# Source one-hots of a graph-attention layer: stored once and loaded, or made anew in every hop

**Trace summary.** One profiled execution on the slowest core, in us unless ns is written; L12 is line 12 of the kernel. 1 busy time (PEld: TensorE's weight loads), 2 busy tenths in 40 slices (PEclk: granted clock), 3 DMA queues, 4 the chain that ended last, 5 costly groups with the idle time before them and its releaser, 6 DMA issues.

```text
span 6545.2 us, 154656 instructions
## 1 busy us (share of the span) xinstructions
PE 4635.4 (71%) x50468; PEld 4302.2 (66%) x50469; DVE 3791.8 (58%) x7589; ACT 437.3 (7%) x1465; POOL 4048.6 (62%) x3707
## 2 busy tenths in 40 slices
PE   3644554451779999996777776777776777776899
PEld 1444443441658888886777776776776677775899
DVE  7776765878885555535555545555544555554211
ACT  0111111111000000000000000000000000001000
POOL 1577776751007777777777776777776777773000
PEclk9655555555999999999999999999999999998999
DMA  3466677650655555544554544455444545553576
GB/s 75 140 196 207 210 211 191 204 180 32 174 167 157 159 159 156 157 142 149 158 157 155 158 151 146 155 158 157 155 155 143 157 154 159 156 156 118 219 271 230
DMA packets 604031, 1069.15 MB, mean 163 GB/s; under 512 B 119906, under 2 KB 428587, under 8 KB 593484
## 3 DMA queue, kind: packets, MB, share of 16 engines
q1 hardware_dynamic: 402952, 424.56, 19.9%
q0 software_dynamic: 131232, 296.59, 16.2%
q10 hardware_dynamic: 69796, 347.36, 16.0%
HBM read 824.70 MB, written 244.61 MB: 163 GB/s over the span
## 4 chain that ended last, share of the span: by engine, by line
PE 41%; DVE 20%; issue 16%; POOL 11%; DMA 7%; DVEq 4%; ACT 1%; POOLq 0%; ACTq 0%; SPq 0%; PEldq 0%; PEld 0%
PE ps L983 24%; POOL U L738 11%; DVE gap L1305 8%; PE ps L1228 6%; PE ps L1003 6%; DVE gap L1294 4%; DMA U<-tab_he,stage 3%; DMA U<-edge_fe 2%; PE ps L1014 2%; DVEq L1294 1%; DVEq L1305 1%; DVE gap L1290 1%; DVE U L1320 1%; DMA U<-tab_f,stage 1%; DVE U L1717 1%
## 5 line engine op out<-in xcount | busy, mean ns | idle before, releaser
L738 POOL DMA_INDIRECT U<-tab_f,stage x2856 | 3085.3, 1080 | 1234.7 <-issue 799.1
L983 PE MATMUL ps<-U,picks 125*128 125x128 bf16 x19584 | 1190.0, 222 | 408.3 <-DVE gap L1305 365.2
L983 PEld LDWEIGHTS ps<-U,picks 125*128 125x128 bf16 x19584 | 1124.3, 99 | 479.2 <-DVE gap L1305 220.1
L1014 PE MATMUL ps<-U 128*125 128x128 f32 x8160 | 1267.6, 288 | 146.9 <-DVE U L1320 144.6
L738 POOL DMA_INDIRECT U<-tab_he,stage x806 | 909.9, 1129 | 447.5 <-issue 234.0
L1014 PEld LDWEIGHTS ps<-U 128*125 128x125 f32 x8160 | 1037.6, 190 | 194.5 <-issue 194.2
L1320 DVE TENSOR_TENSOR U<-U,ex_it 128x512 f32<-128x512 f32 x1020 | 656.5, 644 | 492.9 <-DMA U<-tab_f,stage 391.5
L1272 DVE TENSOR_TENSOR U<-dloc,iota_p 128x500 f32<-128x500 f32 x1225 | 835.1, 682 | 143.8 <-DMA U<-tab_f,stage 98.7
L1116 PE MATMUL ps<-U 125*128 x1632 | 422.4, 440 | 566.6 <-ACT U L870 566.6
L1116 PEld LDWEIGHTS ps<-U 125*128 125x128 f32 x1632 | 363.3, 328 | 626.2 <-issue 626.2
L983 PE MATMUL ps<-split_high,picks 125*128 125x128 bf16 x11016 | 682.4, 219 | 0.0
(11 more groups left out here) (261 smaller groups left out, 3370.0 us busy)
## 6 DMA issues: line engine op xcount, KB each, us to landing
picks<-picks_d ACTq DMA_DIRECT2D x408, 800.0 KB
adj<-gap SPq DMA_DIRECT2D x1408, 64.0 KB
picks_d<-picks SPq DMA_DIRECT2D x102, 800.0 KB, 4.6
edge_fe<-U SPq DMA_DIRECT2D x204, 256.0 KB, 2.8
U<-edge_fe SPq DMA_DIRECT2D x204, 256.0 KB, 2.9
ex_it<-adj SPq DMA_DIRECT2D x30, 1600.0 KB, 6.1
U<-adj SPq DMA_DIRECT2D x30, 1600.0 KB, 6.1
U<-tab_f,stage POOLq DMA_INDIRECT x2856
```

The source lines that it names most:

```text
L738: pool.indirect_dma_start(to[:, k, j, :], None, table, bass.IndirectOffsetOnAxis(ap=stage[:, k, j:j + 1], axis=0)).then_inc(landed[k], 16)
L983: mm = nc.tensor.matmul(bank(7, F), picks[0:BN, t, b, :], split_of(b, b + 1)[0:BN, 0, n, :], start=(b == 0 and n == 0), stop=(b == NB - 1 ...
L1014: mm = nc.tensor.matmul(ps[0:BN, bass.ds(b * F, F)], hot[:, k, j, :], ga[:, k, j, :], start=False, stop=False, skip_group_check=True)
```

**Timings so far.**

- median of 3 runs: 6538.7 us (6536.94 to 6543.59)
- profiled execution: 6547.02 us, span 6545.2 us
- PE busy: 4635.4 us (71%)
- VectorE (DVE) busy: 3791.8 us (58%)
- GpSimd (POOL) busy: 4048.6 us (62%)
- ScalarE (ACT) busy: 437.3 us (7%)
- HBM read, written: 824.70 MB, 244.61 MB

**Task.**

```python
h = _layer_norm(feat, ln1_g, ln1_b)
fh, ft, fe = (h @ W.T for W in (W_head, W_tail, W_ent))     # each (n, 8, 16)
e = leaky_relu(fh[src] * ft[dst], 0.2)
e = einsum('ehd,xhd->eh', e, attn) * log(deg)[dst][:, None] / HD
a = softmax of e over the edges of each dst
f = fe
for _ in range(5):                                           # the hops
    msg = f[src] * a[:, :, None]
    f = 0.85 * segment_sum(msg, dst) + 0.15 * fe
rst = f + feat
out = relu(layer_norm(rst) @ W_ff1.T + b_ff1) @ W_ff2.T + b_ff2 + rst
```

**Patch.** The score pass no longer makes, stores or reloads the one-hots. In each of hops 1 to 4, the scalar engine's queue loads the broadcast row of two-byte source keys (128 edges to 128 partitions) for every half iteration, and VectorE makes the one-hot from it: that of t = 1 in group k = 1, that of t = 0 of the next iteration in group k = 3, each behind the target one-hots and in front of `build_sums`. The first of a hop is made at the end of the hop before. `gather_rows` waits for the making instead of a load.

```diff
-        picks_d = dram("picks_d", (ITERS, ON_PE, P, NB * P), BF16)
...
             def stage_pass(s):
-                with act.Fori(0, ITERS) as r:
-                    for k in range(SLOTS):
-                        act.wait_ge(groups_done, r * SLOTS + (s * GROUPS + k + 1))
-                        stage_group(r, k)
-                        if k % 2 == 0:
-                            t = k // 2
-                            act.dma_start(picks[:, t].rearrange("p b e -> p (b e)"),
-                                          picks_d[bass.ds(r, 1), t].rearrange("o p n -> (o p) n")
-                                          ).then_inc(picks_in[t], 16)
+                for r0, r1 in cut(0, 1, ITERS):
+                    with act.Fori(r0, r1) as r:
+                        for k in range(SLOTS):
+                            act.wait_ge(groups_done, r * SLOTS + (s * GROUPS + k + 1))
+                            stage_group(r, k)
+                            if k == 2 or (k == 0 and r0):
+                                load_src_row(s, r, k // 2)
...
-                for t in range(ON_PE):
-                    act.wait_ge(picks_out[t], 16 * (ITERS + 1))
...
-                pe.wait_ge(picks_in[t], r * 16 + 16 * (picked_before(s) + 1))
+                pe.wait_ge(picks_made[t], r + (picked_before(s) + 2))
...
+            def make_picks(s, r, t):
+
+                dve.wait_ge(src_row_in[t], r * 16 + 16 * (picked_before(s) + 1))
+                by = [P, NB, P // REP, REP]
+                v.tensor_tensor(picks[:, t].rearrange("p b (m q) -> p b m q", q=REP),
+                                src_row[:, t].rearrange("p (m q) -> p m q", q=REP).unsqueeze(1).to_broadcast(by),
+                                node_key[:].unsqueeze(2).to_broadcast(by), ALU.is_equal).then_inc(picks_made[t], 1)
...
                         if k % 2 == 0:
                             weigh_gathered(s, r, k // 2)
+                        if k == 1:
+                            make_picks(s, r, 1)
+                        elif k == SLOTS - 1 and more:
+                            make_picks(s, r + 1, 0)
                         if r0 < BUILD_ITERS and k % 2:
                             build_sums(s, r, k // 2)
...
             def score_groups(r0, r1):
...
-                        if k % 2 == 0:
-                            make_picks(r, k // 2)
...
                 if n < HOPS - 1:
                     split_table(n)
+                    make_picks(n + 1, 0, 0)
```

More of the change, by code:

```diff
@@ L325, in gnn_stack @@
         picks_made = [sem(f"picks_made{t}") for t in range(ON_PE)]
-        picks_out = [sem(f"picks_out{t}") for t in range(ON_PE)]
-        picks_in = [sem(f"picks_in{t}") for t in range(ON_PE)]
         high_ready = sem("high_ready")
@@ L572, in _ @@
             sp.sem_inc(stored[SLOTS - 1], 16)
-            for t in range(ON_PE):
-                sp.sem_inc(picks_out[t], 16)
             sp.wait_ge(table_ready, 1)
@@ L577, in _ @@
             sp.dma_start(rows_of(tab_he[:, F:2 * F]), x_sb).then_inc(table_out, 16)
[L579 to L585, removed]
             for r0, r1 in cut(0, WIN_OUT_AT, FULL_ITERS, ITERS):
@@ L601, in _ @@
                                      ga_wide[:, k, :, F:2 * F]).then_inc(stored[k], 16)
-                        if k % 2:
-                            t = k // 2
[L605 to L608, removed]
             sp.wait_ge(shares_ready, EXP_PARTS)
@@ L800, in stage_group, with load_src_row @@
                 nc.scalar.copy(stage[:, to, :], src_it[:, bass.ds(item_of(r, k, ahead), G)]).then_inc(staged, 1)
+            def load_src_row(s, r, t):
+                act.wait_ge(picks_made[t], r + (picked_before(s) + 1))
+                act.dma_start(src_row[:, t, :], item_src_d[bass.ds(r, 1), t, :].rearrange(
+                    "o e -> (o e)").partition_broadcast(P)).then_inc(src_row_in[t], 16)
             def stage_pass(s):
-                with act.Fori(0, ITERS) as r:
-                    for k in range(SLOTS):
-                        act.wait_ge(groups_done, r * SLOTS + (s * GROUPS + k + 1))
-                        stage_group(r, k)
-                        if k % 2 == 0:
-                            t = k // 2
-                            act.dma_start(picks[:, t].rearrange("p b e -> p (b e)"),
-                                          picks_d[bass.ds(r, 1), t].rearrange("o p n -> (o p) n")
-                                          ).then_inc(picks_in[t], 16)
+                for r0, r1 in cut(0, 1, ITERS):
[5 more added lines that the diff above has]
+                                load_src_row(s, r, k // 2)
             def split_table(n):
@@ L924, in _ @@
                 act.dma_start(rows_of(tab_f)[:, b0:b1], na[:, b0:b1]).then_inc(table_out, 16)
+                load_src_row(s, 0, 0)
                 split_table(s - 1)
-                for t in range(ON_PE):
-                    act.wait_ge(picks_out[t], 16 * (ITERS + 1))
                 stage_pass(s)
@@ L1585, in reduce_scores @@
                                 AX.X, ALU.add).then_inc(scores_done, 1)
[L1587 to L1594, removed]
             def score_groups(r0, r1):
@@ L1616, in _ @@
             dve.wait_ge(srcs_out, 16 * (P // CHUNKS))
+            for t in range(ON_PE):
+                dve.sem_inc(picks_made[t], 1)
             score_groups(0, 1)
```

**Forecast.** It took a TensorE-VectorE ring to bound the hops' window-building iterations, with GpSimd nearly as full and alone the limit in the 28 others. 6539 + 570 (hops) - 15 - 170 gave about 6920 us, 8 in 10 within 6790 to 7050.

**Effect.** The edit cost 9.8% of the run time.

| | before | after |
|---|---|---|
| median | 6537.82 us (4 runs, 6535.87 to 6543.59) | 7182.53 us (4 runs, 7180.55 to 7186.22) |
| ratio to before | 1 | 1.0982, 95% interval [1.0968, 1.0995] |
| span of the profiled execution | 6545.2 us | 7180.7 us |
| first to last making or use of `picks` in hops 1 to 4 | 1951.7 to 5961.0 us | 1828.4 to 6599.4 us |
| mean granted TensorE clock over the span | 0.874 | 0.850 |

What follows compares the result with a forecast made beforehand.

Steps and rivals of the forecast that it cites:

- the direction: Whole kernel: slower with chance 0.96, same 0.01, faster 0.03.
- the ring: Hops 1 to 4, window-building iterations: making one-hots before the sums lengthens the TensorE-VectorE loop 2.8 us each, some 490 us.
- stretched gathers: Hops 1 to 4: longer VectorE work slows GpSimd's gathers, perhaps 20 us where windows are built, some 60 us elsewhere.
- The score pass: Last phase: without 3.6 us of VectorE work and 1.6 MB of stores an iteration, 170 us come back.
- the hop starts: Starts of the hops: picks loads that go away give back perhaps 15 us.
- the floor of the gathers: Score pass: 806 GpSimd gathers at 1.26 us each would be 1016 us, against 1357 us held.
- score pass and loads: Score pass and hop starts together: 170 us and 15 us back, -185 us.
- The other side: Hops and score pass: gathers speed up without 800 KB loads, VectorE's waits absorb the making; about 6350 us, faster chance 0.03.

**Why the prediction was wrong.**

The change cost 645 us, 6538 to 7183; the forecast was 382 us, with 7050 us as its upper bound. The main cause of the cost is the place of the making: it lengthened a ring between TensorE and VectorE, for about 445 us, and TensorE's clock fell because of it, for another 247 us. With the making left out the kernel took 6423 us, 759 us less. The forecast had the direction and the ring right, and left out the clock.

**The ring, right and a little too dear.** The forecast said that the new operation stands in the closed ring of row gather, factors, window products and window sums, and makes it longer by 1.82 us less the 0.51 and 0.35 us that VectorE had waited there: 2.8 us in each of 176 iterations, 490 us. With TensorE's clock held up by filler matmuls the kernel took 6936 us, and with the making left out 6423 us. The 513 us between them are this term together with what stretched gathers cost. By the pace of the iterations that build, 22.18 against 19.65 us, the ring has 2.5 us of it, about 445 us in all: VectorE's operations back to back overlap a little, which the forecast did not count.

**TensorE's clock, missing from the sum: the main error.** The forecast took the length of the row gather as it was before, 4.4 us. The chain through the ring was lengthened by an operation of VectorE during which TensorE has nothing to do, so TensorE's idle time ahead of each row gather went from about 1.2 to 2.4 us in hops 2 to 4, and from 0.4 to 1.6 us or more in hop 1. In the second gather of an iteration looked at closely the granted clock then was 0.72 in the mean, part of it at 1.2 GHz, and the gather took 6.0 us in place of 4.4; over the four hops 166 of 352 gathers ran so. The mean of their matmuls went from 222 to 248 ns. Filling that idle time with 32 unused matmuls put the clock back to 1.00 and took 247 us off the kernel. Half the making, 1.02 us, left the clock at 1.00 and cost only 180 us, where the whole making costs 759 us. The Trainium skill says in "TensorE: Matmul & The Clock Gate", section "HAM oscillation — how this bites in real kernels", that waits between short bursts of matmuls let the clock be throttled again, so that the next burst starts cold. The 4.48 us against 2.85 us for the same 48 matmuls agree, though here it was about every other burst, not each one.

**Stretched gathers, right in kind.** The forecast gave them 80 us in the hops, 60 of them in the 28 iterations without window work and 20 in the others. The 28 iterations went from 17.6 us without making to 19.3 us with it, and to 17.3 us with a sum of 1.88 us, which reads a single tile, in the making's place: 50 to 60 us. In the others nothing shows; dropping two of 14 gathers left them at 23.6 us, and took 76 us off the kernel in all. There GpSimd is hardly the limit, since the ring is longer still. It is the limit once the making is moved off the ring: with the making in front of VectorE's wait for the row gather the kernel took 6791 us. There the gathers took 1207 ns in place of 1080, dropping two of them gave 6411 us, and the one-tile sum in the same place gave 6425 us.

**The score pass, right in kind and too large.** The forecast had 170 us back there, and 15 us at the hop starts from the loads that go away. With the making left out of the hops the kernel took 6423 us, against 6545 us for the kernel before on the same chip, so both together were worth 121 us, and here 64 us of the miss lie. The kernel before with neither making nor store in its score pass took 109 us less; nothing shows that the loads gave any of it, since the hops took 4003 us with the loads and 4003 us with neither loads nor making. The step that failed is the floor of the gathers. The forecast let the score pass fall toward 1.26 us for each of its 806 gathers; GpSimd was held for 1237 us (792.7 busy, 444.6 idle) in place of 1357, or 1.53 us each, because the idle part, 447.5 us before, stayed. It also named both the 3.6 us of VectorE work and the 1.6 MB of stores an iteration. With the making kept and the stores gone the kernel took 6554 us, so the stores were worth nothing. The making's price there, too, was in GpSimd's gathers, 1146 ns with it and 984 ns without.

**The sum.** The terms by these runs, in us:

| term | forecast | measured |
|---|---|---|
| longer ring | 490 | about 445 |
| TensorE's clock | 0 | 247 |
| stretched gathers | 80 | about 60 with the clock held up |
| score pass and loads | -185 | -121 |
| change in all | 385, given as about 382 | 645 |

Of the miss of 263 us, 247 are the clock and 64 the score pass with the loads, less 57 us that ring and gathers together were put too high (570 against 513). The 9 us left over are the forecast's rounding to 6920 (the terms give 6924) and differences of some us between the chips on which the runs stood.

**The other side.** The forecast named as the way to a faster kernel that the 800 KB loads had crowded the gathers. They had not: gathers of the hops took 1079 ns without the loads and 1080 ns with them.

**What to carry to other kernels.**

When an operation is put on a chain between two engines, price it twice: its own length less the slack there, and what its length does to the engine that now waits. Here TensorE's idle time of 1.2 us ahead of a burst was free, and with 2.4 us about every other burst ran in part at half the clock. The length of that idle time alone does not decide, though: with half the making it was 1.6 us in hops 2 to 4 and cost nothing, and with the whole making it was 1.56 to 1.75 us in hop 1, where the clock fell as often as in the other hops. What else decides, no run here shows. A wait of an engine is room for new work only if nothing else is held up: here a VectorE operation over two SBUF tiles held up GpSimd's gathers, an operation over one tile of the same length did not. If such an operation must stay, two pieces with other work between them can be cheaper than one: the kernel took 7183 us with the making on the ring, 6791 us with it in one piece off the ring, and 6523 us in two pieces, 0.3% below the kernel that loaded its one-hots. Three pieces, of which the third stood on the ring again, took 6551 us.

**What the runs showed of the hardware.**

- A gather that GpSimd starts while VectorE works on two SBUF tiles is mostly held until that work has ended, and ends 0.82 us after it. Every one of the 57 that started beside a making in the kernel after ended 0.82 us after the making, wherever in it they had started. One gather, of 0.95 us by itself, took 3.37 us beside three such operations back to back (the weighing, the target one-hots and the making, 4043.94 to 4046.68). There are exceptions: with the making in two pieces, 110 of the 264 gathers that started in the first 0.1 us of a piece were not stretched. Why these got through is open.
- Operations of VectorE that read one SBUF tile stretched no gather: beside a tensor_reduce of 1.88 us 768 gathers took 946 ns in the mean and 962 at most, and beside the window sums, whose other input is in PSUM, 351 took 945 ns. The Trainium skill, "SBUF — State Buffer", section "Who interferes with whom", states that a VectorE instruction with two SBUF inputs contends with a GpSimd instruction that reads SBUF and that tensor_reduce never contends; both agree with these rows. It also reports that tensor_tensor did not stall DMAs in a probe, and infers as the reason that issuing them needs only the other half of the shared port pair. For these indirect gathers, which read their indices from SBUF, the 3.37 us and the 6791 against 6425 us say otherwise, and the measurement decides.
- The clock's price came with the longer making only: with 13 of 25 buckets made it was nothing (granted 1.00), with all 25 it was 247 us.
- 82 MB of stores less in the score pass, and 1.6 MB of loads less an iteration in the hops (157 down to 63 GB/s), took nothing off the time that shows. The DMA engines were 69% busy in the score pass before and half busy in the hops, and bandwidth was no limit in either.
